# Mask rows of two tiles stacked to eight on two partition groups: one 512-column mask matmul for each score bank

### What does this kernel compute?

```python
x = _layernorm(x + _L0_gnn_ref(x, nodemask, adj, adj, ...))   # changed layer
x = _layernorm(x + _L1_gnn_ref(x, adj, W))
x = _layernorm(x + _L2_gnn_ref(x, adj, ...))
x = _layernorm(x + _L3_gnn_ref(x, adj, ...))

def _L0_gnn_ref(x, mask, adjacency_mat, distance_mat, W_qkv, W_out, b_out):   # 8 heads of 64
    q, k, v = ...                                    # x @ W_qkv
    dots = jnp.einsum('bhid,bhjd->bhij', q, k) * scale
    m2 = mask[:, None, :, None] & mask[:, None, None, :]
    dots = jnp.where(m2, dots, -big)
    attn = jax.nn.softmax(dots, axis=-1) * LA
    adj = jnp.where(m2, adjacency_mat[:, None], 0.0)
    dist = jnp.where(m2, distance_mat[:, None], big)
    attn = attn + LG * adj + LD * jnp.exp(-dist)
    return (attn @ v) ... @ W_out + b_out
```

### What does the change do?

The mask rows of the two tiles of a score bank are stacked to eight contraction rows (four for each tile, with zeros in the column operand where the tile's rows don't apply), and a second copy is kept at partition 64. Each score bank gets one mask matmul of 512 columns in place of two of 256; the even bank's reads partitions 0 to 7, the odd bank's 64 to 71. The mixmat step has two matmuls of 128 columns in place of four of 64. VectorE makes `mi` and `mj` with two operations of 256 elements on 72 partitions; before, they were of 512 and 256 elements on 4. SyncE loads the mask rows twice, and GpSimd clears `masks` once at the start.

```diff
+MR = N + 8
+MASK_ROWS = (slice(0, 8), slice(N, N + 8))
...
-    "mask_in": 16
+    "mask_in": 32
...
-        mcst = sb("mcst", [4, 1 + P])
-        masks = sb("masks", [4, T * (P + N)], U8)
-        mi = sb("mi", [4, T, P], BF16)
-        mj = sb("mj", [4, T, N], BF16)
+        mcst = sb("mcst", [MR, 1 + 2 * P])
+        masks = sb("masks", [MR, T * P], U8)
+        mi = sb("mi", [MR, T // 2, P], BF16)
+        mj = sb("mj", [MR, T // 2, 2, N], BF16)
...
-                    sp.dma_start(masks[:, :], mask_g[a]).then_inc(SEM["mask_in"], 16)
+                    if isinstance(a, int) and a == 0:
+                        sp.wait_ge(masks_zero, 1)
+                    for rows in MASK_ROWS:
+                        sp.dma_start(masks[rows, :], mask_g[a]).then_inc(SEM["mask_in"], 16)
...
+            pool.memset(masks[:, :], 0).then_inc(masks_zero, 1)
             pool.memset(adjB[:, :, :], 0.0).then_inc(zero_ready, 1)
...
-                dve.wait_ge(*count("mask_in", g, 16))
-                dve.scalar_tensor_tensor(out=mi[:, :, :], in0=masks[:, 0:T * P].rearrange("p (t n) -> p t n", n=P),
-                                         scalar=mcst[:, 0:1], in1=mcst[:, 1:1 + P].rearrange("p (a n) -> p a n", a=1)
-                                         .broadcast_to([4, T, P]), op0=ALU.max, op1=ALU.mult)\
-                   .then_inc(SEM["mask_rows"], 1)
-                dve.tensor_scalar(flat(mj[:, :, :]), masks[:, T * P:T * (P + N)], mcst[:, 0:1], None,
-                                  ALU.max).then_inc(SEM["mask_rows"], 1)
+                dve.wait_ge(*count("mask_in", g, 32))
+                for m, dst in enumerate((mi[:, :, :], mj[:, :, :, :].rearrange("p t k n -> p t (k n)"))):
+                    dve.scalar_tensor_tensor(out=dst, in0=masks[:, m * 2 * P:(m + 1) * 2 * P].rearrange("p (t n) -> p t n", n=P),
+                                             scalar=mcst[:, 0:1], in1=mcst[:, 1 + m * P:1 + (m + 1) * P]
+                                             .rearrange("p (a n) -> p a n", a=1).broadcast_to([MR, T // 2, P]),
+                                             op0=ALU.max, op1=ALU.mult).then_inc(SEM["mask_rows"], 1)
...
             def mixmat(g, i):
-                for t in range(T):
-                    ins = pe.matmul(dst[:, t * N:(t + 1) * N], mi[:, t, :], mj[:, t, :],
+                for t in range(T // 2):
+                    ins = pe.matmul(dst[:, t * P:(t + 1) * P], mi[0:8, t, :], mj[0:8, t].rearrange("p k n -> p (k n)"),
                                     start=True, stop=True)
...
             def score(g, i):
-                for e in range(2):
-                    for k in range(2):
-                        pe.matmul(dst[e][:, k * HP * N:(k + 1) * HP * N], mi[:, 2 * i + k, :],
-                                  mj[:, 2 * i + k:2 * i + k + 1, :].broadcast_to([4, HP, N]),
-                                  start=(k == 0), stop=False, skip_group_check=True)
+                for e, rows in enumerate(MASK_ROWS):
+                    pe.matmul(dst[e][:, :], mi[rows, i, :],
+                              mj[rows, i].rearrange("p k (a n) -> p k a n", a=1).broadcast_to([8, 2, HP, N]),
+                              start=True, stop=False, skip_group_check=True)
```

More of the change, by code:

```diff
@@ L116 @@
 PER = {
-    "xT_in": 32, "x_in": 16, "adjA_in": 16, "adjB_in": 32, "adjC_in": 32, "mask_in": 16, "out_done": 32, "xT_hi": 2, "xT_lo": 2, "mask_rows": 2,
+    "xT_in": 32, "x_in": 16, "adjA_in": 16, "adjB_in": 32, "adjC_in": 32, "mask_in": 32, "out_done": 32, "xT_hi": 2, "xT_lo": 2, "mask_rows": 2,
     "xb_ready": 1, "expA_ready": 1, "mix_sum": 1, "mix_ready": 1,
@@ L275, in graph_layers @@
         w2_scaled = ctx.enter_context(nc.semaphore("w2_scaled"))
+        masks_zero = ctx.enter_context(nc.semaphore("masks_zero"))
         ones_ready = ctx.enter_context(nc.semaphore("ones_ready"))
@@ L356, in graph_layers @@
         adjT_h = adj_t.rearrange("(g t h) m n -> g h m t n", t=T, h=2)
-        mask_g = mask_rows.rearrange("a (g n) -> g a n", n=T * (P + N))
+        mask_g = mask_rows.rearrange("a (g n) -> g a n", n=T * P)
         block = ctx.enter_context(nc.Block())
@@ L1319 @@
     ones3[[0, 32, 64]] = 1.0
-    mrow = _np.zeros((4, 1 + P), _np.float32)
-    mrow[:, 0] = [1, 0, 1, 0]
-    mrow[0:2, 1:1 + N] = [[-BIG], [BIG]]
-    mrow[2:4, 1 + N:] = [[-BIG], [BIG]]
-    m = a["nodemask"]
-    rows = _np.broadcast_to(m.reshape(1, GRP, T * P), (4, GRP, T * P))
-    cols = _np.repeat(_np.moveaxis(m.reshape(GRP, T, 2, N), 2, 0), 2, axis=0).reshape(4, GRP, T * N)
+    mrow = _np.zeros((MR, 1 + 2 * P), _np.float32)
+    for first in (0, N):
+        for k in range(2):
+            at = first + 4 * k
+            mrow[at:at + 4, 0] = [1, 0, 1, 0]
+            mrow[at:at + 2, 1:1 + N] = [[-BIG], [BIG]]
+            mrow[at + 2:at + 4, 1 + N:1 + P] = [[-BIG], [BIG]]
+            mrow[at:at + 4, 1 + P + k * N:1 + P + (k + 1) * N] = 1.0
+    m = a["nodemask"]
+    rows = _np.moveaxis(m.reshape(GRP, T // 2, 2, P), 2, 0)
+    rows = _np.repeat(rows, 4, axis=0).reshape(8, GRP, T // 2 * P)
+    cols = m.reshape(GRP, T // 2, 2, 2, N).transpose(3, 0, 1, 2, 4).reshape(2, 1, GRP, T // 2, 2 * N)
+    cols = _np.broadcast_to(cols, (2, 2, GRP, T // 2, 2 * N)).reshape(4, GRP, T // 2 * P)
+    cols = _np.broadcast_to(cols, (2, 4, GRP, T // 2 * P)).reshape(8, GRP, T // 2 * P)
     arrays = {
         "x": a["x"], "x_t": a["x"].reshape(B * N, D).T, "adj": a["adj"], "adj_t": _np.swapaxes(a["adj"], 1, 2),
-        "adj_row0": a["adj"][:, 0, :].reshape(B // 2, P).T, "mask_rows": _np.concatenate([rows, cols], axis=2).reshape(4, -1),
+        "adj_row0": a["adj"][:, 0, :].reshape(B // 2, P).T, "mask_rows": _np.concatenate([rows, cols], axis=2).reshape(8, -1),
         "wqkv": _np.moveaxis(a["L0_gnn_W_qkv"].reshape(D, H, 3, DH), 2, 0).reshape(3, D, H * DH), "w_out": a["L0_gnn_W_out"].reshape(HP, 2, DH, D)[_np.arange(HP)[:, None], _np.array([[0, 1], [1, 0]] * (HP // 2))].reshape(HID, D), "b_out": a["L0_gnn_b_out"],
```

### What does the profiler show before the change?

The page is one execution under the profiler, slowest core; times in us unless marked ns, Lnnn a source line. Parts: engine busy times, 40 slices in busy tenths (PEclk is TensorE's granted clock), DMA queues, the critical chain, the costliest instruction groups (busy, mean ns, idle before and its releaser), DMA issues.

```text
span 1182.8 us, 29171 instructions
## 1 busy us (share of the span) xinstructions
PE 1127.0 (95%) x10416; PEld 951.4 (80%) x10416; DVE 919.8 (78%) x2223; ACT 595.7 (50%) x1266; POOL 572.5 (48%) x731
## 2 busy tenths in 40 slices
PE   5889999999999999999999999999999999999875
PEld 4768888888888888888888888888888888888763
DVE  6675887878788887878877788788778878777865
ACT  2536465454646445474544647454464645546331
POOL 2426356382644628264472735537273553826341
PEclk9899999999999999999999999999999999999897
DMA  7010102010010201001020100102001010100000
GB/s 233 24 28 1 46 3 67 1 48 21 22 44 0 67 0 44 22 22 44 0 67 0 43 24 22 44 0 67 0 23 44 18 49 0 42 8 28 2 23 18
DMA packets 52868, 37.22 MB, mean 31 GB/s; under 512 B 28182, under 2 KB 47707, under 8 KB 52827
## 3 DMA queue, kind: packets, MB, share of 16 engines
q1 hardware_dynamic: 51272, 35.09, 9.7%
q10 hardware_dynamic: 1554, 1.58, 0.5%
HBM read 28.27 MB, written 8.39 MB: 31 GB/s over the span
## 4 chain that ended last, share of the span: by engine, by line
PE 90%; DVE 5%; ACT 2%; POOL 1%; issue 1%; DMA 0%; SPq 0%; POOLq 0%; DVEq 0%; ACTq 0%
PE bank L1022 22%; PE bank L1024 21%; PE bank L1023 20%; PE bank L1093 3%; PE bank L1128 3%; PE bank L1163 2%; PE bank L1220 2%; PE bank L1201 2%; PE bank L1106 2%; PE bank L1294 2%; PE bank L1258 2%; DVE oT_lo L709 2%; PE bank L1083 1%; PE bank L1284 1%; PE bank L1248 1%; PE bank L1182 1%
## 5 line engine op out<-in xcount | busy, mean ns | idle before, releaser
L529 POOL TENSOR_TENSOR prob<-prob,srec 128x512 f32<-128x512 f32 x64 | 71.6, 1118 | 146.9 <-DVE srec L832 146.9
L467 POOL TENSOR_SCALAR var<-mv 128x2 f32<-128x2 f32 x128 | 29.0, 227 | 208.6 <-DVE mv L779 208.6
L786 DVE TENSOR_SCALAR x<-x,mv,rstd 128x256 f32<-128x256 f32 x256 | 119.0, 522 | 3.8 <-POOL rstd L470 3.3
L590 ACT ACTIVATE v<-bank 64x256 f32<-64x256 f32 x256 | 96.7, 378 | 17.7 <-PE bank L1024 15.4
L477 POOL TENSOR_TENSOR bhT<-hT,be 128x512 f32<-128x512 f32 x16 | 18.3, 1144 | 168.3 <-PE bank L1172 168.3
L775 DVE BATCH_NORM_STATS2 stats<-x 128x6 f32<-128x256 f32 x256 | 96.4, 418 | 4.4
L470 POOL TENSOR_TENSOR rstd<-var,negh 128x2 f32<-128x2 f32 x128 | 91.1, 712 | 10.7
L534 POOL TENSOR_TENSOR prob<-prob,mix 128x512 f32<-128x512 f32 x64 | 86.7, 1355 | 6.0 <-POOL prob L529 1.9
L918 DVE TENSOR_TENSOR hT_lo<-r,hT_hi 128x512 fp32r<-128x512 f32 x64 | 69.7, 1089 | 22.4 <-ACT hT_hi L633 22.2
L1022 PE MATMUL bank<-wo_hi,oT_hi 128*128 128x256 f32 x256 | 75.1, 293 | 8.9 <-DVE oT_lo L709 8.9
L1022 PE MATMUL bank<-w_hi,hT_hi 128*128 128x258 f32 x256 | 75.8, 296 | 2.7 <-DVE hT_lo L918 2.1
(11 more groups left out here) (202 smaller groups left out, 3697.9 us busy)
## 6 DMA issues: line engine op xcount, KB each, us to landing
xTin<-in_x_t SPq DMA_DIRECT2D x32, 256.0 KB, 2.8
xin<-in_x SPq DMA_DIRECT2D x16, 512.0 KB, 3.7
out_x<-x SPq DMA_DIRECT2D x32, 256.0 KB
adjA<-in_adj SPq DMA_DIRECT2D x16, 128.0 KB, 2.5
adjB<-in_adj_t SPq DMA_DIRECT2D x32, 64.0 KB, 3.1
adjC<-in_adj_t SPq DMA_DIRECT2D x32, 64.0 KB, 2.3
r<-in_wqkv ACTq DMA_DIRECT2D x2, 512.0 KB, 4.1
x<-in_wqkv SPq DMA_DIRECT2D x1, 512.0 KB, 8.2
```

The source lines that it names most:

```text
L529: pool.tensor_tensor(rows_of(u), rows_of(u), srec[:, k, :].rearrange("p (h a) -> p h a", a=1) .broadcast_to([P, 2 * HP, N]), ALU.mult).the ...
L590: ins = act.activation(v[e * N:(e + 1) * N, i, gr, :, :], src[gr * N:(gr + 1) * N, e], ACT.Copy)
L786: ins = dve.tensor_scalar(x[:, t, :], x[:, t, :], mv[layer][:, t, 0:1], rstd[layer][:, t:t + 1], ALU.subtract, ALU.mult)
```

### How long did it take before?

| | before |
|---|---|
| median time, 3 runs | 1185.63 us (1184.97 to 1186.13) |
| span of the profiled execution | 1182.8 us |
| its own time | not among the three timed runs; its span is 2.8 us below their median |
| TensorE matmul busy | 1127.0 us, 95% |
| VectorE busy | 919.8 us, 78% |
| ScalarE busy | 595.7 us, 50% |
| GpSimd busy | 572.5 us, 48% |
| DMA engines | 10.3% of 16 engines' span |
| chain that ended last | 90% TensorE, 5% VectorE, 2% ScalarE |

### Faster or slower?

The kernel needs nearly the same time, 0.18% less.

| | before | changed |
|---|---|---|
| median time | 1185.47 us (20 runs) | 1183.49 us (20 runs, 1180.68 to 1188.17) |
| ratio to before | | 0.9982, 95% interval 0.9976 to 0.9989 |
| span of the profiled execution | 1182.8 us | 1180.6 us |
| TensorE busy | 1127.0 us | 1120.3 us |
| TensorE, VectorE, GpSimd in the chain that ended last | 90%, 5%, 1% | 67%, 8%, 10% |

The kernel got faster by 0.18%, 2.0 us, where about 6.4 us were forecast. TensorE's busy time fell by 6.7 us; the end came only 2.2 us earlier in the profiled execution.

What follows compares the result with a forecast made beforehand. TensorE was taken to bound the steady state, so 32 score steps saving 0.21 us each give 6.8 us: 1185.6 - 6.8 = 1178.8, plus 0.4 for new waits makes 1179.2 us, range 1176.5 to 1184.0.

Steps and rivals of the forecast that it cites:

- the 0.2% that had been given a chance of 0.13: Whole kernel: the time stays within 0.2% of before, chance 0.13; faster by over 0.2% had 0.83, slower 0.04.
- two row groups overlap: Score step: two 512-column mask matmuls on separate row groups take 0.22 us, saving 0.21; without overlap time stays near 1185.
- The inference from the q-k products on quarters of the array: Score step: 64 products on quarters take 1.09 us, 32 on halves 1.08, so two row groups halve the cost.
- price for the columns: Mask matmuls of a score step: streaming 1,024 columns in turn takes about 0.43 us of the 0.54.
- the change of array shape stays: Around the mask matmuls of a score step: some 0.10 us on each side is the shape change and stays.
- the way to a slower kernel: Mask pair: switching row group 0 to 64 costs a 0.10 us drain, without overlap, 32 times: 1188.8 us; slower 0.04.
- time cut from TensorE's list reaches the end almost whole: Steady state, 500 to 600 us: TensorE is busy 99.2 us of 100, VectorE 81.3, so TensorE cuts should count.
- 0.4 us given back to new waits: Whole kernel: new waits take back 0.4 us, moving the forecast from 1178.8 to 1179.2 us.
- 32 times: Score steps: all 32 save 0.21 us each, 6.8 us in all.
- The small terms: Mixmat about nothing; VectorE's column operation maybe 0.1 us more a group, off the path; second load and clearing off it.
- the microsecond that the prediction allowed: Kernel start: it may move a microsecond either way.
- held to be off the path: Kernel start: the second mask load and the clearing of the mask buffer are off the path.

### Why was the prediction wrong?

**The cause.** The change shortens TensorE's list by 0.43 us in each of 16 groups, half in each of two score steps. The first step stands ahead of the up products and its half reaches the end. The second stands between the up products and the stat step (eight small matmuls that add up the squares of the hidden layer), where TensorE waits for a chain over other engines: ScalarE's eviction and squares, VectorE's low parts, GpSimd's sums. This chain begins with the up products and did not get shorter: from the first up product to the stat step it is 11.81 us in both kernels. So the second half turned into a longer wait. The time went from 1185.47 to 1183.49 us, 2.0 us and not 6.4; it lies inside the stated range of 1176.5 to 1184.0, but a gain of 0.18% is within the 0.2% that had been given a chance of 0.13. With the overlap kept only in the first score step the kernel took 1182.47 us, as fast as with both (1183.49); kept only in the second it took 1185.94, as slow as before (1185.47). With GpSimd's sums halved in both kernels (half of each sum left out), a group took 69.56 us without the change of the masks and 69.14 with it: the whole 0.42 us, against 0.21 us with the full sums (69.79 to 69.58).

**That two row groups overlap: right.** The mask pair took 0.39 us for two matmuls of 0.384 each, and 0.60 us when both read the same partitions. From the pair's start to the q-k products it is 0.32 us against 0.54. The inference from the q-k products on quarters of the array (17 ns each, 34 on halves) was sound. Its price for the columns has a slip: two 512-column matmuls at 0.23 us between starts make 0.46 us and not 0.43. It did no harm, as overlap was worth 0.21 us: with both matmuls on the same partitions the q-k products followed after 0.53 us, with the two groups after 0.32. The Trainium skill, "TensorE: Matmul & The Clock Gate", section "Part 3: Packing small matmuls — row/col tiling", says that matmuls on different row groups run at the same time, and the trace agrees.

**That the change of array shape stays: right.** The 512-column matmul ahead of the masks still starts 0.33 us before them, while its like start 0.23 us apart. The Trainium skill, "TensorEngine Tiling (Array Packing)", section "Key Properties", says that a switch of the tiling mode drains the engine; by that rule the 0.10 us is paid on entering the mask pair with any number of matmuls in it, and the trace agrees: the 0.33 us is the same ahead of four matmuls and of two. That it is this drain and nothing else, no run shows. No drain showed between row group 0 and row group 64, which was the way to a slower kernel.

**That time cut from TensorE's list reaches the end almost whole: wrong, and this is the step that failed.** It was read from TensorE's busy share, 99.2 us of 100, and the term that goes with it, 0.4 us given back to new waits, was taken from no row; the wait at the stat step took back 0.21 to 0.22 us a group, some 3.5 us over 16. Matmuls in turn start 0.12 us apart where each is listed with 0.28, so neighbours overlap in the list, and a wait of 0.2 us hides under it: the kernel before waited 0.20 us a group at the stat step (0.25 us behind the last down matmul against 0.12 with halved sums, and 1.02 us for the step against 0.95) while its trace listed one such wait, in the last rounds. The sign was there to be read: GpSimd's last sum ended at 592.68 us, the last down matmul had started at 592.58 with its like 0.12 apart, so TensorE was free at 592.70, and the stat step started at 592.83, 0.15 us after the sum, as in the changed kernel. TensorE was waiting there already, so any cut between the up products and that step had to be lost. The sum should have been 16 times 0.22 us, 3.5 us, and not 32 times.

**The small terms.** Mixmat took 0.28 us in both, as forecast. VectorE's operation for the columns rose from 0.334 to 0.475 us, as forecast, and its other one fell from 0.73 to 0.47; neither showed in a wait of the steady groups. At the start, the first mixmat step came 0.77 us later (25.23 us against 24.46), within the microsecond that the prediction allowed. The clearing of the mask buffer, held to be off the path, delayed SyncE's first load by 0.46 us, as the program makes that load wait for GpSimd's clearings; but with the clearing moved to VectorE, and the load back at 2.26 us, the first matmul still started at 13.73 us. How the start comes out stays open. Of the 3.5 us that the first score steps can bring, the 12 steady groups brought 2.5 us; the first and last rounds brought none and cost 0.3 in the profiled executions, 2.2 us in all, close to the 2.0 us of the medians.

**Moving the waiting step.** With the stat step put 0.4 us of work later on TensorE, its wait vanished and a wait of 5.7 us in all for GpSimd's `xT_lo` came up at the next group's k product (the first product of its input with the weights of k); a group still took 69.60 us. Both waits are on one chain. From the stat step to that k product it is 13.98 us in the changed kernel and 13.99 in the kernel before, set by GpSimd's work from the stat result to `xT_lo`, 12.37 us in both; the k product starts 0.13 us after it in every kernel that was run. So a cut on TensorE's list in that stretch is lost as well, as this run shows for 0.4 us: of a group's 69.8 us, only in the 44.0 from the k product to the up products was a cut seen to be worth its size. Shortening a link ahead of the stat step, as the halved sums did, moved the period.

### What carries over to other kernels?

When an engine is 99% busy, mark the places where it takes results of a chain that began with its own earlier work, and compare the two arrival times. Time cut between the chain's beginning and its end is worth only what the engine lags behind the chain there, which can be nothing, and time cut outside it was worth all here. A busy share of overlapping matmuls does not show waits of a tenth or two of a microsecond; the distance between neighbouring starts does. A wait that is removed by reordering may come up again further along the same chain, so shorten a link of the chain, and try it by leaving part of one link's work out. And read the program's own waits before taking a start behind another engine's end for chance.

### What was unexpected of the hardware?

Two matmuls of 512 columns with 8 contraction rows each, on partitions 0 to 7 and 64 to 71 and into two banks, cost hardly more than one: 0.39 us together, 0.384 alone. The granted clock of TensorE at the edges differed between profiled executions (means of 0.94 to 0.97 from 71 to 133 us, and of 0.89 to 1.00 from 1120 to 1150 us). Such a mean is of stretches at full clock, 2.4 GHz, and a few microseconds at half of it, 1.2 GHz: in the changed kernel it stood at 0.50 from 72.4 to 75.6 us. Between 500 and 600 us it stood at 1.00, and the periods of the steady groups agreed within 0.1 us from group to group.
